# A fused Perceiver block on one core: bias rows added by vector engines, more expert tiles spilled, and three pieces of work moved

## The chip, the cores and the metric

One core of one Trainium2 chip. The metric is the device time of one execution, in microseconds (us), median of the runs shown. The engines are TensorE (PE; PEld is its weight load), VectorE (DVE), ScalarE (ACT), GpSimd (POOL) and the DMA engines, whose queues are fed here by SyncE (SP) and by POOL.

## The reference, cut to what matters

x is 512 tokens of 512 channels, the context 8192 keys of 512 channels. All is float32, with 16 heads of 32 channels.

```
h  = layernorm(x)
x  = x + softmax(q(h) k(ctx)^T / sqrt(32)) v(ctx) @ xWo + bo          # cross attention
h  = layernorm(x)
q, k = elu(h @ aWq + bq) + 1, elu(h @ aWk + bk) + 1;  v = h @ aWv + bv
x  = x + causal_linear_attention(q, k, v) @ aWo + bo                   # 4 chunks of 128 tokens
h  = layernorm(x)
p  = softmax(h @ router_w^T + router_b);  top 2 of 8 experts, weights normalised
x  = x + sum_k w_k * (h @ expert_weights[k])
```

None of the biases is zero. The three bias rows that the change treats are `bo` of the cross attention, `bv` of the linear attention and `bo` of the linear attention.

## The kernel before, in words

Every float32 product is made as three products of a high and a low part (high·high, high·low, low·high), each a matmul of one pass. The high part is a rounded copy that ACT writes; the low part is the difference, made by DVE, or by POOL for the weights of the last stage. The program has three stages, each a block with one hand-written list of instructions for each engine and semaphores between the lists; a stage begins when all engines have left the one before.

**project_context** makes keys and values of 16 blocks of 512 keys. Before the loop, block 0 is done by hand: DVE makes the keys' low parts (`keys_out`, L312), the low part of the next context block (`split_next`, L326), then the norm of x (`norm_on_vector`, L69 to L76), then copies two value tiles (`values_out`, L322). PE makes the values of block 0 (L410), then transposes the normed x (L437), for which it waits for `xn_ready`, and projects the queries (L444). ACT makes the square root of the norm (L271) after its own `split_next` and `values_out`. SP stores the keys of a block when both parts are there and then loads the context block after the next.

**attend** goes through 16 heads, and in each through 64 key tiles k in quads of four. PE makes the scores of a tile (L701), ACT the exponential (L838), PE the values of a few quads in bursts (L714), and between them, up to head 14, a first pass over the keys of a later head (L686, maxima by DVE, L767). Softmax denominators are sums over quads. A string gives each quad an owner: B is added by POOL (L802, `pool_sum`), D is added by a DMA that POOL issues ("fold", L791, `dma_sum`), P is summed by PE with a matrix of ones (L726). POOL goes through its quads in order; a fold also waits until the fold before it has landed. The ring of exponentials has 8 quads: quad q of the last head waits (`slot_free`) until quad q-8 of the same ring has been used by its owner. The denominators of head h-1 are finished inside head h, behind tile `DEN_AT` (30), in the last head behind tile `LAST_DEN_AT` (29): PE waits for the last fold, sums `dma_sum` (L736), waits for POOL, sums `pool_sum` (L740). The last head's own denominators come at the end of the stage. In the last head no first pass stands between the scores, and scores alternate over six banks.

**finish** is the rest. The denominators come back from DRAM (L978), DVE inverts them and copies four 16-row pieces into `rden` (L1356), PE spreads them (L1063), ACT and DVE scale the attention and split it (L1236, L1239, L1360, L1363). POOL meanwhile writes its constants (L994 to L1014) and then the low part of the first weight (`split_low`, L1020). There are 13 weights (five projections, eight experts) in a ring of three, each with a load by SP, `split_high` on ACT (L1220) and `split_low` on POOL. PE then runs, in this order: output projections of token tiles 0 and 1 (L1044), transposition of tile 0 (L1053), projection 2, transposition 1, linear values 0 (L1075), projection 3, transposition 2, values 1, transposition 3, values 2, values 3; queries and keys of the linear attention (L1102); transposition of the keys (L1108); the causal chunks with the second output projection among them; the router; and 32 expert tiles of 12 matmuls (L1182). Each projection and each linear value tile ends with one matmul that adds a bias row: `brow_ones` (33 rows) by `brow` (33 rows, row 0 the high and row 32 the low part of the bias; L1047 and L1077). DVE adds each projection to the residual `x4` and norms it (L1331 to L1342). In `both_parts` (L1394) DVE adds two SBUF tensors for each of the eight query and key tiles, right behind the next tile's `negative_part` (L1387).

The expert tiles use seven banks. Tile n needs the bank of tile n-7. The first `SPILL` tiles are copied by ACT to SBUF (`spill_out`, L1307), so a tile with n-7 < SPILL waits for that copy and every later one for DVE's weighted addition to `x4` (L1508), which can begin only when the routing coefficients are done (L1457 to L1499).

## Time and profile before

| | us |
|---|---|
| median of 3 runs (1414.28 to 1417.08) | 1415.77 |
| profiled execution, its device time | 1414.55 |
| its span in the trace | 1412.8 |
| PE busy | 1365.0 |
| POOL busy | 807.2 |
| DVE busy | 870.2 |
| ACT busy | 704.5 |

Times in rows are microseconds from the span's start; 1.75 us of the execution lie around the span. A busy PE is a PE with a matmul in its pipeline.

### The profile page before, as it was taken

What the parts mean: (1) busy time and instruction counts of PE and PEld (TensorE: products, weight loads), DVE (VectorE), ACT (ScalarE), POOL (GpSimd) and SP (SyncE); (2) the same over time, 40 slices, a digit from 0 to 9 for tenths busy, and PEclk for the clock granted to TensorE, in tenths of its full rate; (3) what the DMA queues carried; (4) which work ended last, traced back from release to release, by engine and by line L of the source; (5) the groups of instructions that cost most, each with busy time, mean ns of one, the idle gap of its engine ahead of it and who ended that gap; (6) DMA issues with size and microseconds to landing.
All of it is one profiled execution on the core that took longest, in us unless ns stands there. A gap on an engine that the chain in (4) does not pass through costs nothing. (4 is left out here: it accounts for less than half of the span.)

```text
span 1412.8 us, 19451 instructions
## 1 busy us (share of the span) xinstructions
PE 1365.0 (97%) x7222; PEld 906.5 (64%) x7222; DVE 870.2 (62%) x1358; ACT 704.5 (50%) x1280; POOL 807.2 (57%) x269
## 2 busy tenths in 40 slices
PE   8999999999989999999999999999999985988989
PEld 7678888888855555555555555556555432776777
DVE  5333434343478788788878787878788403456552
ACT  4222222122257677666766676667677763431310
POOL 4000000000039999999999999999999975321441
PEclk9999999999999999999999999999999998999999
DMA  8386665757458988898899888988898575300120
GB/s 277 108 256 197 193 212 182 227 168 239 140 161 196 198 205 201 194 223 189 203 196 215 188 203 194 218 194 198 198 212 189 120 142 161 119 31 1 52 68 30
DMA packets 110706, 243.64 MB, mean 172 GB/s; under 512 B 18017, under 2 KB 51041, under 8 KB 95138
## 3 DMA queue, kind: packets, MB, share of 16 engines
q1 hardware_dynamic: 99250, 159.74, 37.9%
q0 software_dynamic: 11376, 82.84, 29.4%
q8 instruction: 49, 0.80, 0.2%
q14 instruction: 31, 0.25, 0.1%
HBM read 99.39 MB, written 53.61 MB: 108 GB/s over the span
## 5 line engine op out<-in xcount | busy, mean ns | idle before, releaser
L802 POOL TENSOR_TENSOR pool_sum<-prob,pool_sum 128x2048 f32<-128x2048 f32 x140 | 670.2, 4787 | 402.6 <-PE out_ps L714 393.9
L767 DVE TENSOR_REDUCE parts<-pass 128x1 f32<-128x512 f32 x952 | 580.5, 680 | 132.1 <-PE pass L686 130.7
L838 ACT ACTIVATE prob<-score 128x512 f32<-128x512 f32 x868 | 441.8, 616 | 147.3 <-PE score L701 147.3
L701 PE MATMUL score<-qs,keys 97*128 97x512 f32 x993 | 404.6, 411 | 3.6 <-PEq L87 2.4
L686 PE MATMUL pass<-keys,qs 96*128 96x512 f32 x952 | 379.0, 398 | 0.0
L701 PEld LDWEIGHTS score<-qs,keys 97*128 97x128 f32 x993 | 187.7, 189 | 149.3 <-issue 90.7
L714 PE MATMUL out_ps<-prob,vh 128*32 128x512 f32 x1792 | 212.3, 597 | 0.9 <-ACT prob L838 0.9
L686 PEld LDWEIGHTS pass<-keys,qs 96*128 96x128 f32 x952 | 181.5, 191 | 38.5 <-issue 5.6
L247 ACT ACTIVATE khi<-proj,bk_sb 128x512 fp32r<-128x512 f32 x64 | 43.8, 690 | 216.5 <-PE proj L397 214.2
L312 DVE SCALAR_TENSOR_TENSOR klo<-proj,bk_sb,khi 128x512 fp32r<-128x512 f32 x64 | 47.8, 750 | 117.4 <-ACT khi L247 117.4
L714 PEld LDWEIGHTS out_ps<-prob,vh 128*32 128x32 f32 x1792 | 48.4, 109 | 107.7 <-issue 81.9
L1020 POOL TENSOR_TENSOR w_low<-w_raw,w_high 128x2048 fp32r<-128x2048 f32 x13 | 60.2, 4643 | 74.2 <-ACT w_high L1220 74.1
L410 PE MATMUL proj<-whi,chi 128*128 128x512 f32 x256 | 100.0, 391 | 0.3 <-ACT o_part L254 0.2
L410 PE MATMUL proj<-whi,clo 128*128 128x512 f32 x256 | 99.8, 390 | 0.0
L410 PE MATMUL proj<-wlo,chi 128*128 128x512 f32 x256 | 99.8, 390 | 0.0
L397 PE MATMUL proj<-clo,whi 128*128 128x512 f32 x240 | 94.3, 393 | 0.0
L397 PE MATMUL proj<-chi,wlo 128*128 128x512 f32 x240 | 93.9, 391 | 0.0
L397 PE MATMUL proj<-chi,whi 128*128 128x512 f32 x240 | 93.9, 391 | 0.0
L791 POOL DMA_DIRECT2D dma_sum<-prob x79 | 73.6, 931 | 29.6 <-ACT prob L838 21.2
L322 DVE COPY o_part<-proj 128x512 f32<-128x512 f32 x32 | 22.0, 691 | 80.4 <-PE proj L410 80.4
L410 PEld LDWEIGHTS proj<-whi,chi 128*128 128x128 f32 x256 | 48.1, 188 | 11.6 <-issue 0.8
L410 PEld LDWEIGHTS proj<-whi,clo 128*128 128x128 f32 x256 | 48.1, 188 | 10.2
(218 smaller groups left out, 1375.4 us busy)
## 6 DMA issues: line engine op xcount, KB each, us to landing
dma_sum<-prob POOLq DMA_DIRECT2D x79, 1024.0 KB, 9.3
keys<-keys_high SPq DMA_DIRECT2D x112, 256.0 KB, 4.8
keys_high<-khi SPq DMA_DIRECT2D x16, 1024.0 KB, 4.4
keys_low<-klo SPq DMA_DIRECT2D x16, 1024.0 KB, 7.8
values<-o_part SPq DMA_DIRECT2D x16, 1024.0 KB, 8.8
vh<-values SPq DMA_DIRECT2D x32, 512.0 KB, 7.3
o_part<-in_ctxT SPq DMA_DIRECT2D x15, 1024.0 KB, 10.8
keys<-keys_low SPq DMA_DIRECT2D x56, 256.0 KB, 4.5
```

The lines of the kernel that those rows point to most:

```text
L247: act.activation(khi[:, u, g, :], bank[g][:, :], ACT.Identity, bias=bk[:, g:g + 1]).then_inc(khi_done, 1)
L312: dve.scalar_tensor_tensor(klo[:, u, g, :], bank[g][:, :], bk[:, g:g + 1], khi[:, u, g, :].bitcast(F32), ALU.add, ALU.subtract).then_inc(k ...
L397: m = pe.matmul(bank[g][:, :], w[:, 0, c, g * P:(g + 1) * P], x[:, u, c, :], start=c == 0 and n == 0, stop=c == C - 1 and n == 2)
L410: m = pe.matmul(bank[4 + t % 2][:, :], x[:, u, c, t * P:(t + 1) * P], w[:, 1, c, :], start=c == 0 and n == 0, stop=c == C - 1 and n == 2)
L686: pe.matmul(pass1[n % UNIT_BANKS][:, :], qs[0:KS, h % 3, t * P:(t + 1) * P], keys[0:KS, u, c * 512:(c + 1) * 512], start=True, stop=True). ...
L701: pe.matmul(score_bank(h, k)[:, :], keys[0:KM, u, k * P:(k + 1) * P], qs[0:KM, h % 3, :], start=True, stop=True).then_inc(score_ready, 1)
L714: m = pe.matmul(out_ps[j * HD:(j + 1) * HD, :], vh[:, 4 * q + j, :], one(h, 4 * q + j), start=q == 0, stop=q == QUADS - 1)
L767: dve.tensor_reduce(parts[:, n % C, n // C:n // C + 1], pass1[n % UNIT_BANKS][:, :], AX.X, ALU.max).then_inc(part_done, 1)
L791: pool.dma_start(dma_sum[:, h % 2, :], four(h, q), accum_op=ALU.add).then_inc(dma_added[h % 2], 16)
L802: pool.tensor_tensor(total, four(h, q), total, ALU.add).then_inc(pool_added, 1)
L838: act.activation(one(h, k), score_bank(h, k)[:, :], ACT.Exp, scale=1.0 / math.sqrt(HD)).then_inc(exp_done, 1)
L1020: pool.tensor_tensor(wlo[:, w % RING], raw[:, w % RING], whi[:, w % RING].bitcast(F32), ALU.subtract).then_inc(w_lo, 1)
```

## The change

`SPILL` goes from 5 to 9 (tiles 6 to 8 to `att`, free once the linear attention's low parts are made), with the copies and the split of expert 3 in another order on ACT. The three bias rows are loaded once, spread over all partitions by the DMA. Two of them are added by POOL to all of `x4` (before the first addition of a projection, and after the first norm); the third is added by DVE when it copies the linear values out of PSUM, which ACT did before. The 12 bias matmuls, the split of the rows and two memsets go. In the last head, quad 12 goes from D to B and the denominators of head 14 come behind tile 37. In the projection stage the norm of x is in front of the first keys' low parts on DVE, and its root in front of `values_out` and `split_next` on ACT.

```diff
-LAST_TAIL_AT, LAST_DEN_AT = 5, 29
+LAST_TAIL_AT, LAST_DEN_AT = 5, 37
-LAST_OWNER = "DBBDBBDBPDBPDPPP"
+LAST_OWNER = "DBBDBBDBPDBPBPPP"
...
# project_context, ACT
-            step(0, 0, True, False)
+            keys_out(0, 0, 0, 0)
             act.wait_ge(var_ready, 1)
             act.activation(rstd[:, C:2 * C], rstd[:, 0:C], ACT.Sqrt).then_inc(std_ready, 1)
+            values_out(0, 4, True)
+            split_next(0, 0)
...
# project_context, DVE
+            dve.wait_ge(x_in, 16)
+            norm_on_vector(dve, link, xs, xs, stats, mv, rstd, var_ready, std_ready, xn_ready, 1)
             keys_out(0, 0, 0)
             split_next(0, 0)
-            dve.wait_ge(x_in, 16)
-            norm_on_vector(dve, link, xs, xs, stats, mv, rstd, var_ready, std_ready, xn_ready, 1)
             values_out(0, 4, True)
...
# finish
-    SPILL = 5
+    SPILL = 9
-        spill = [x[:, j, :] for x in (up, down, rec) for j in range(2)]
+        spill = [x[:, j, :] for x in (up, down, rec) for j in range(2)] + [att[:, j, :] for j in range(C)]
+        biases = sb("bias_rows_all", [P, 3, D])
...
# SP
-            sp.dma_start(rows[:, :, :], ins["bias_rows"]).then_inc(biases_in, 16)
+            sp.dma_start(biases[:, :, :], ins["bias_rows"].to_broadcast([P, 3, D])).then_inc(biases_in, 16)
...
# POOL
-            link(pool.memset(brow[:, :, :].bitcast(F32), 0.0))
-            link(pool.memset(brow_ones[:, :].bitcast(F32), 1.0))
...
-            for w in range(EXPERTS + 1):
+            def add_bias(row):
+
+                pool.tensor_tensor(x4[:, :, :], x4[:, :, :], biases[:, row, :].unsqueeze(1).to_broadcast([P, C, D]),
+                                   ALU.add).then_inc(x_biased, 1)
+
+            split_low(0)
+            pool.wait_ge(x_in, 16)
+            pool.wait_ge(biases_in, 64)
+            pool.wait_ge(alo_first, C)
+            add_bias(0)
+            for w in range(1, LINEAR_O):
+                split_low(w)
+            pool.wait_ge(xn_ready, C)
+            add_bias(2)
+            for w in range(LINEAR_O, EXPERTS + 1):
                 split_low(w)
...
# PE, out_projection (linear_values in the same way)
-                pe.wait_ge(rows_lo, 1)
-                pe.matmul(bank[b][:, :], brow_ones[:, :], brow[:, row, :], start=False, stop=True).then_inc(wo_ps, 1)
+                                      start=c == 0 and n == 0, stop=c == C - 1 and n == 2)
+                m.then_inc(wo_ps, 1)
...
# ACT
-            act.wait_ge(consts, CONSTS)
-            act.activation(brow[0:1, :, :], rows[:, :, :], ACT.Copy).then_inc(rows_hi, 1)
...
-            def values_out(t):
-                act.wait_ge(v_ps, t + 1)
-                act.activation(v[:, t, :], bank[4 + t][:, :], ACT.Copy).then_inc(v_ready, 1)
...
             def spill_out(n):
                 act.wait_ge(y_ps, n + 1)
-                act.activation(spill[n], bank[Y_BANKS[n]][:, :], ACT.Copy).then_inc(y_spilled, 1)
+                if n == 6:
+                    act.wait_ge(alo_ready, C)
+                act.activation(spill[n], bank[Y_BANKS[n % 7]][:, :], ACT.Copy).then_inc(y_spilled, 1)
...
             split_high(EXPERTS + 2, wo_ps, 2 * C)
-            for n in range(4, SPILL):
+            for n in (4, 5):
                 spill_out(n)
-            for e in range(3, E):
+            split_high(EXPERTS + 3, y_ps, tiles_until(0))
+            for n in range(6, SPILL):
+                spill_out(n)
+            for e in range(4, E):
                 split_high(EXPERTS + e, y_ps, tiles_until(e - 3))
...
# DVE, add
                 dve.wait_ge(wo_ps, C * n + t + 1)
+                if t == 0:
+                    dve.wait_ge(x_biased, n + 1)
                 dve.tensor_tensor(x4[:, t, :], bank[b][:, :], x4[:, t, :], ALU.add).then_inc(added, 1)
...
# DVE
-            dve.wait_ge(rows_hi, 1)
-            dve.tensor_tensor(brow[HD:BR, :, :], rows[:, :, :], brow[0:1, :, :].bitcast(F32), ALU.subtract).then_inc(rows_lo, 1)
             dve.wait_ge(router_hi, 1)
             dve.tensor_tensor(rwlo[:, :, :], rw[:, :, :], rwhi[:, :, :].bitcast(F32), ALU.subtract).then_inc(router_lo, 1)
-            dve.wait_ge(x_in, 16)
...
             transposed_low(3, 3, 0)
+            for t in range(C):
+                dve.wait_ge(v_ps, t + 1)
+                dve.tensor_tensor(v[:, t, :], bank[4 + t][:, :], biases[:, 1, :], ALU.add).then_inc(v_ready, 1)
```

## Rows read from the trace of the kernel before

**Rows 1.** The page's busy times: us, share of the span, instructions.

```profile
PE 1365.0 (97%) x7222; PEld 906.5 (64%) x7222; DVE 870.2 (62%) x1358; ACT 704.5 (50%) x1280; POOL 807.2 (57%) x269
```

**Rows 2.** Timeline of the first block: start us, us, engine, line, operation.

```profile
17.31 2.73 DVE L312 SCALAR_TENSOR_TENSOR klo<-proj,bk_sb,khi 128x512 fp32r<-128x512 f32 x4 [0.74 <-ACT khi L247]
...
20.77 2.29 DVE L326 TENSOR_TENSOR clo<-o_part,chi 128x2048 fp32r<-128x2048 f32 x1 [0.73 <-ACT chi L260]
...
22.98 2.87 DVE L69 BATCH_NORM_STATS2 stats<-o_part 128x6 f32<-128x512 f32 x4
...
27.41 1.91 DVE L76 TENSOR_SCALAR o_part<-o_part,mv,rstd 128x512 f32<-128x512 f32 x4
...
29.43 1.94 PE L437 MATMUL proj<-ident,o_part 128*128 128x128 f32 x16 [1.47 <-issue]
```

**Rows 3.** DMA issues of the first 60 us: KB each, median us to landing.

```profile
o_part<-in_x SPq DMA_DIRECT2D x1, 1024.0 KB, 8.8
```

**Rows 4.** Timeline of PE in the last head.

```profile
1136.43 1.94 PE L736 MATMUL pass<-dma_sum,ones 128*32 128x512 f32 x8 [2.82 <-DMA dma_sum<-prob]
...
1167.41 1.06 PE L736 MATMUL pass<-dma_sum,ones 128*32 128x512 f32 x8 [2.17 <-DMA dma_sum<-prob]
```

**Rows 5.** Timeline of ACT in the last head, tiles 30 to 32.

```profile
1142.07 1.57 ACT L838 ACTIVATE prob<-score 128x512 f32<-128x512 f32 x3 [1.51 <-PE score L701]
```

**Rows 6.** Timeline of POOL in the last head.

```profile
1144.70 0.86 POOL L791 DMA_DIRECT2D dma_sum<-prob  x1
...
1153.47 4.89 POOL L802 TENSOR_TENSOR pool_sum<-prob,pool_sum 128x2048 f32<-128x2048 f32 x1
1160.40 0.87 POOL L791 DMA_DIRECT2D dma_sum<-prob  x1 [2.04 <-DMA dma_sum<-prob]
```

**Rows 7.** Timeline of POOL at the start of the last stage.

```profile
1177.43 1.37 POOL L1003 MEMSET bias_split<- 33x1536 f32 x1
...
1182.83 4.51 POOL L1020 TENSOR_TENSOR w_low<-w_raw,w_high 128x2048 fp32r<-128x2048 f32 x1
```

**Rows 8.** Line 1356 on DVE: ns min/median/max, first and last start.

```profile
L1356 DVE COPY masked<-masked x4: 223/541/674, 1180.8 to 1182.6; 16x128 f32<-16x128 f32 x4
```

**Rows 9.** Chain of waits in the last stage: start us, us, what.

```profile
1192.88 4.41 PE fin L1044 x12
...
1201.31 0.59 PE fin L1053 x4
...
1204.65 0.43 PE fin L1047
...
1223.16 22.01 PE fin L1102 x96
...
1248.04 0.67 PE fin L1108 x4
```

**Rows 10.** Timeline of DVE in the last stage.

```profile
1240.41 2.98 DVE L1394 TENSOR_TENSOR o_part<-o_part,rec 128x512 f32<-128x512 f32 x1
...
1309.97 4.35 DVE L1342 TENSOR_SCALAR xn<-res,mv,rstd 128x512 f32<-128x512 f32 x1
...
1352.43 4.70 DVE L1508 SCALAR_TENSOR_TENSOR res<-fin,coef,res 128x512 f32<-128x512 f32 x7
```

**Rows 11.** Timeline of POOL in the last stage.

```profile
1216.70 13.76 POOL L1020 TENSOR_TENSOR w_low<-w_raw,w_high 128x2048 fp32r<-128x2048 f32 x3 [16.87 <-ACT w_high L1220]
1238.18 4.67 POOL L1020 TENSOR_TENSOR w_low<-w_raw,w_high 128x2048 fp32r<-128x2048 f32 x1 [7.72 <-ACT w_high L1220]
...
1309.44 4.60 POOL L1020 TENSOR_TENSOR w_low<-w_raw,w_high 128x2048 fp32r<-128x2048 f32 x1
```

**Rows 12.** Timeline of PE at expert tile 12.

```profile
1353.32 0.47 PE L1182 MATMUL fin<-w_high,xnT_high 128*128 128x512 f32 x1 [3.54 <-DVE res L1508]
```

**Rows 13.** Windows: PE, PEld, DVE, ACT, POOL busy (x), granted clock, DMA share, GB/s.

```profile
1353.20:1359.00 5.80, 5.68 (x18) 4.57 (x19) 4.68 (x7) 0.00 (x0) 3.76 (x1) 0.71 0.01 4
```

**Rows 14.** DMA issues of the last stage's first 28 us.

```profile
masked<-denominators SPq DMA_DIRECT2D x4, 32.0 KB, 4.9
```

More of the change, by code:

```diff
@@ L912, in finish @@
         cols = sb("bias_cols", [P, 3, C])
-        rows = masked[0:1, 0, 0:3, :]
-        BR = HD + 1
-        brow = sb("bias_split", [BR, 3, D], F32R)
-        brow_ones = sb("bias_ones", [BR, P], F32R)
+        biases = sb("bias_rows_all", [P, 3, D])
         rw = sb("router", [P, C, E])
@@ L937, in finish @@
         w_hi, w_lo = sem("w_hi"), sem("w_lo")
-        rows_hi, rows_lo, router_hi, router_lo = sem("rows_hi"), sem("rows_lo"), sem("router_hi"), sem("router_lo")
+        x_biased, router_hi, router_lo = sem("x_biased"), sem("router_hi"), sem("router_lo")
         vec_max = sem("vec_parallel")
@@ L955, in finish @@
         SPREAD = 1 + 4
-        CONSTS = SPREAD + 1 + 1 + 3 + 2 + 1
         block = ctx.enter_context(nc.Block())
@@ L1038, in _, with out_projection @@
             TERMS = ((0, 0), (0, 1), (1, 0))
-            def out_projection(t, b, w, row):
+            def out_projection(t, b, w):
                 for c in range(C):
                     for n, (i, j) in enumerate(TERMS):
-                        pe.matmul(bank[b][:, :], (ahi, alo)[i][:, c, tokens(t)], (whi, wlo)[j][:, w % RING, c, :],
-                                  start=c == 0 and n == 0, stop=False)
-                pe.wait_ge(rows_lo, 1)
-                pe.matmul(bank[b][:, :], brow_ones[:, :], brow[:, row, :], start=False, stop=True).then_inc(wo_ps, 1)
+                        m = pe.matmul(bank[b][:, :], (ahi, alo)[i][:, c, tokens(t)], (whi, wlo)[j][:, w % RING, c, :],
+                                      start=c == 0 and n == 0, stop=c == C - 1 and n == 2)
+                m.then_inc(wo_ps, 1)
             def transpose(t, b, n):
@@ L1074, in linear_values @@
                     for n, (i, j) in enumerate(TERMS):
-                        pe.matmul(bank[4 + t][:, :], (xhi, xlo)[i][:, c, tokens(t)], (whi, wlo)[j][:, LINEAR_V % RING, c, :],
-                                  start=c == 0 and n == 0, stop=False)
-                pe.matmul(bank[4 + t][:, :], brow_ones[:, :], brow[:, 1, :], start=False, stop=True).then_inc(v_ps, 1)
-            out_projection(0, 4, 0, 0)
-            out_projection(1, 5, 0, 0)
+                        m = pe.matmul(bank[4 + t][:, :], (xhi, xlo)[i][:, c, tokens(t)], (whi, wlo)[j][:, LINEAR_V % RING, c, :],
+                                      start=c == 0 and n == 0, stop=c == C - 1 and n == 2)
+                m.then_inc(v_ps, 1)
+            out_projection(0, 4, 0)
+            out_projection(1, 5, 0)
             transpose(0, 0, 0)
-            out_projection(2, 6, 0, 0)
+            out_projection(2, 6, 0)
             transpose(1, 1, 0)
             linear_values(0)
-            out_projection(3, 7, 0, 0)
+            out_projection(3, 7, 0)
             transpose(2, 2, 0)
@@ L1148, in linear_projection @@
                 pe.wait_ge(w_lo, LINEAR_O + 1)
-                out_projection(t, b, LINEAR_O, 2)
+                out_projection(t, b, LINEAR_O)
             causal_scores(0)
@@ L1248, in _ @@
             transposed(1, 1, 0)
-            def values_out(t):
-                act.wait_ge(v_ps, t + 1)
-                act.activation(v[:, t, :], bank[4 + t][:, :], ACT.Copy).then_inc(v_ready, 1)
-            values_out(0)
             root(3, 0)
@@ L1257, in _ @@
             split_high(LINEAR_Q)
-            values_out(1)
             transposed(3, 3, 0)
             split_high(LINEAR_K, wo_ps, C)
-            values_out(2)
-            values_out(3)
             split_high(LINEAR_O, v_ps, C)
```

## The prediction, made before the changed kernel was built or run

> **What bounds it now.** Read the page's busy times first: TensorE is busy 97% of the span [rows 1], so time goes only where PE stands still, runs at its lower clock, or has fewer matmuls. Next the timelines of PE, for gaps near the edits: 1.47 us in front of the transposed norm [rows 2], 2.82 and 2.17 us in front of sums of denominators [rows 4], 3.54 us in front of expert tile 12 [rows 12]. Then the chain of waits in the last stage: behind the start of the first projection (I call 1192.88 T0) it is nearly all PE [rows 9]. Last the timelines of DVE and POOL side by side, for DVE instructions longer than their kind: L1394, 0.68 alone, took 2.98 and ended with POOL's L1020; L1342, 0.55 alone, took 4.35 beside another one [rows 10, 11]; the four copies of L1356 took up to 0.67 for 0.22 [rows 8]. I read that as a lock: DVE with two SBUF inputs, or with a fast copy or scalar form, waits for the POOL instruction under way, and gets in at its end. DVE instructions that read PSUM don't wait: seven of L1508 ran at 0.67 each beside POOL [rows 10].
>
> **Projection stage: -1.5.** The normed x ends at 27.41+1.91 = 29.32, PE's last value product at 27.96. With the norm first, DVE starts it at 16.6 (x landed at 6.03+8.8 = 14.8 [rows 3]): 2.87 of statistics, some 1.5 of aggregation and root, 1.9 of scaling, ready near 22.9. Low parts follow, 2.73, to 25.6, the split 2.29 to 27.9, the two copies to 29.2 [rows 2]; the queries want the copies only after the transpositions and their evacuation, at 30.6. The root goes ahead of ACT's value copies, which then come at 20.8 and 22.5, before PE needs their banks (22.1, 24.8). So PE waits for nothing: -1.47, bounds 0 and -1.5. Queued behind: SP's eight stores of block 0 and its load of context block 2 leave 5.5 us later and land near 42; ACT wants that block at 45. PE stays busy up to the last head, so the gain carries.
>
> **Last head: -6.3.** PE stopped at 1133.61 for head 14's last fold [rows 4], and tile 30's exponential began at 1142.07 [rows 5]. Now PE goes on; ACT finishes tile 29 near 1136.0 and runs at 0.5 a tile to tile 37, 1140.1. Then denominators (1.9) and values (1.9) hold PE, and tile 38 begins near 1141.8, where it was 1142.07+8x0.5 = 1146.0: -4.2. At the end the fold of quad 12, issued at 1160.40, held PE until 1167.41 [rows 4, 6]. It becomes a POOL addition. POOL: fold 6 issued at 1144.70 lands after 7.0, fold 9 goes at 1151.7, then two additions of 4.89 [rows 6], done at 1162.1. PE arrives at 1165.24-4.2 = 1161.0 and needs 0.9 for `dma_sum`: a tie, the last sums start at 1162.1 instead of 1168.30. Ring: tile 56 (near 1152.5) waits for fold 6, landed 1151.7. Bounds -3 (POOL or the ring late) and -7.
>
> **Start of the last stage: +3.0.** POOL loses two memsets, 1.68 us with their gaps [rows 7]. Nothing waits for them, but L1020 now starts at 1181.15, not 1182.83, and DVE's four copies start at 1180.8 [rows 8]. In the trace one copy got in behind each short POOL instruction. Now one goes behind the mask, one behind the iota, and the third meets a POOL instruction of 4.51 [rows 7]: the last ends near 1185.9 instead of 1182.83. PE's spreading waits for all four, and everything up to T0 behind it. Bounds 0 and +3.3. ACT's 1.5 us and DVE's 1.75 us on the split rows end beside PE's wait or products: nothing.
>
> **T0 to the transposed keys: +2.0.** Removed are eight bias matmuls: the chain shows 0.43 for one [rows 9], and with the slower start of the group behind, 0.45 to 0.65, some 4.2 together. Added is POOL's sum over x4, as long as L1020 of the same shape, 4.6 (bounds 4.5 and 5): T0 to T0+4.6. DVE's first addition waits for it; the projection was to end at T0+4.45, so 0.2 late. Behind it on POOL is the low part of weight 1, to T0+9.25. Token tile 0 wants its L1342 at T0+6.95, a form that rows 10 show locked, so it ends at T0+9.55. PE, done with two projections at T0+7.2, stands for 2.4 us and transposes at T0+9.6, where it was 1201.31, T0+8.4. From there six bias matmuls are gone (-3.05), other waits tie, and L1102 starts at T0+28.5 (was T0+30.2). POOL's second sum makes its row of three [rows 11] one of four, T0+23.7 to T0+42.6 with DVE's entries. L1394 for tiles 0, 1 and 2 waits for its ends; DVE needs some 1.45 a tile against PE's 2.72 and catches up, but ACT splits expert 0 late (T0+47), so POOL's low part of it runs to T0+51.8, and behind that DVE needs 4.8 as it did behind 1242.85. The transposed keys start at T0+56.7, were at 1248.04, T0+55.2: +1.5. A new pause of 2.4 us on PE may bring the lower clock: after 3.54 us of pause the granted clock was 0.71 over 5.8 us, part of it at the 1.2 level, 1.7 us lost [rows 13]. I add 0.5. Bounds -4.2 (no lock bites) and +3.5. DVE's four value copies with bias take over ACT's, 0.7 each, beside L1102: nothing.
>
> **Linear attention: -1.9.** Four bias matmuls end projections on the chain, 0.43 to 0.6 each. The two in front of DVE's additions are fully on it. Bounds -1.5 and -2.4.
>
> **Expert tiles: -5.4.** Tile 12 waited 3.7 us from its predecessor's end for DVE's sixth addition [rows 12], and the low clock took 1.7 more [rows 13]. With nine spilled, tiles 12 to 15 wait for ACT copies of tiles 5 to 8, long made. Tile 16 needs the tenth addition, in the old times at 1360.5. The coefficients are ready near 1349.2; ACT's later split of expert 4 frees DVE early from the lock once and takes it again. Five additions at 0.67, then the low part of expert 5 starts at 1352 and holds the SBUF-fed ones to 1357; five more end at 1360.4: a tie. Bounds -2.5 and -5.5. ACT's wait for `alo_ready` is old by then. This rests on additions fed from SBUF being locked, for which no row is direct. The Trainium skill, "SBUF — State Buffer", section "Who interferes with whom", says that a DVE instruction with two SBUF inputs contends with a GpSimd instruction that reads SBUF; without that the tenth addition would be there 4 us early, and the sum the same -5.4.
>
> **Sum.** -1.5 -6.3 +3.0 +2.0 -1.9 -5.4 = -10.1, made against the profiled execution, 1414.55, which is 1.2 under the median; it gives 1404.5 there and 1415.8-10.1 = 1405.7 for the median. The row DMA grows from 6 to 768 KB ahead of x and two weights in SP's queue; at the megabyte per some 3 us that this queue moves when full, their landings shift by 2 to 3 us, all with more room.
>
> **Rivals.**
> The locks bite in neither place: then -1.5 -6.3 -4.2 -1.9 -5.4 = -19.3, 1396.5. For: the copies miss by 0.4 us only, and POOL's spans are rough. Against: every long DVE instruction of the last stage ends with a POOL one. Chance 0.12. One of the two is missed: 1399 to 1402.5, chance 0.15.
> Tile 16 waits: the lock comes one addition earlier or the coefficients later, 1 to 2 us, and the clock falls again, 1.7: 1408.5 to 1411. For: the tie above; by the page's rule that the later one blocks fully, a single missed entry costs 4.6. Chance 0.15.
> The last head gives only its first gap or less, since POOL or the ring sets the end (POOL falls behind by each fold it waits for): -2 to -3, 1409 to 1410. Chance 0.05.
> Slower: the spread row load is slow. The denominators' four small loads took 4.9 each [rows 14], some 128 KB in 6 us; at such a rate 768 KB take 36 us and land near 1211, while ACT's first copy, at 1185 before, waits for all four small loads. Then all behind it shifts by some 23 more: near 1429. It turns to slower when it lands after 1200. For: a load that reads one row 128 times is nowhere in the trace. Against: pieces are 2 KB or more, as the weights'. Chance 0.03.
>
> **Numbers.** The forecast has chance 0.50, with its own range 1402.5 to 1409 (the unknown pieces: the last head, one low-clock stretch). Leaving out the first rival's end and the slow load, 1398 to 1411 holds 8 in 10. A measurement here can tell 0.2%, 2.8 us: faster 0.93 (all but the last rival and a few mishaps on one side), same 0.04, slower 0.03.
>
> **What would show it.** Right: no idle of PE at L437; L736 of head 14 without wait and the last one behind POOL; L1356 with one copy of 4 us or more; L1342 of token tile 0 near 2.6 us and a pause of PE of 2.4 us at the first L1053; L1394 long three or four times; no pause at tile 12. Wrong: L1356 short and T0 not later relative to the stage's start; PE waiting at tile 16; `biases_in` as what ACT waits for. If the transposed keys start before T0+54, the lock is priced too high.

## The result, and the profile after

The changed kernel takes 1406.09 us (median of 4 runs, 1404.14 to 1406.53) against 1415.86 for the kernel before (4 runs): ratio 0.9927, 95% interval 0.9904 to 0.995. The forecast was 1405.7. The profiled execution took 1406.53 us (span 1404.8) where that of before took 1414.55: 8.0 us less, with 10.1 forecast between these two. The sums per stage below are between the profiled executions, since only they show stages.

The busy times on the page of the changed kernel, which answer to [rows 1]:

```profile
PE 1360.3 (97%) x7210; PEld 906.8 (65%) x7210; DVE 883.2 (63%) x1361; ACT 702.9 (50%) x1279; POOL 819.6 (58%) x269
```

PE has 12 matmuls and 4.7 us of work less, DVE and POOL 13 and 12 us more. Now the places of the edits, in order of time.

**Projection.** Timeline of DVE, then of PE, in the first block (start us, us, engine, line, operation), against [rows 2]:

```profile
16.83 2.87 DVE L69 BATCH_NORM_STATS2 stats<-o_part 128x6 f32<-128x512 f32 x4
...
21.26 1.92 DVE L76 TENSOR_SCALAR o_part<-o_part,mv,rstd 128x512 f32<-128x512 f32 x4
```

```profile
27.98 1.91 PE L439 MATMUL proj<-ident,o_part 128*128 128x128 f32 x16
```

The norm is ready at 23.18 (22.9 forecast) and PE transposes at 27.98 with no idle in front: 1.45 us earlier. At the first product of the first pass the gain is 1.3 (400.4 for 401.7); at its last one, in head 14, 0.9 is left (1112.3 for 1113.2), though the instructions between are the same. This point moved between 1110.5 and 1116.0 over the profiles of this study.

**Last head.** Timelines of PE, ACT and POOL, against [rows 4], [rows 5] and [rows 6]:

```profile
1136.63 1.07 PE L738 MATMUL pass<-dma_sum,ones 128*32 128x512 f32 x8
...
1159.78 1.04 PE L738 MATMUL pass<-dma_sum,ones 128*32 128x512 f32 x8
1161.82 1.06 PE L742 MATMUL pass<-pool_sum,ones 128*32 128x512 f32 x8 [1.00 <-POOL pool_sum L804]
```

```profile
1140.74 0.60 ACT L840 ACTIVATE prob<-score 128x512 f32<-128x512 f32 x1 [1.17 <-PE score L703]
```

```profile
1144.09 0.88 POOL L793 DMA_DIRECT2D dma_sum<-prob  x1
...
1151.61 0.87 POOL L793 DMA_DIRECT2D dma_sum<-prob  x1 [2.02 <-ACT prob L840]
1152.22 9.54 POOL L804 TENSOR_TENSOR pool_sum<-prob,pool_sum 128x2048 f32<-128x2048 f32 x2
...
1166.23 0.53 POOL L992 MEMSET masked<- 128x512 f32 x1 [4.46 <-POOLq L539]
```

Neither sum of the folds waits, and the last one waits 1.00 us for POOL, which ends at 1161.76. The profile puts the 2.02 us in front of the fold of 1151.61 down to an exponential, but those of its quad were done by 1141.8. What came last is the landing of the fold before it: 7.5 us lie between the two issues, as between the two in the kernel before (1152.86 and 1160.40), where the profile names that DMA. From the last product of the first pass to the last sums it is 49.5 us, was 55.1: -5.6. To the first memset of the last stage it is 53.9, was 59.0: -5.1. That memset (1166.23) is the zero of all stage times below.

**Start of the last stage.** Timelines of DVE and POOL, against [rows 7] and [rows 8]:

```profile
1174.65 5.35 DVE L1362 COPY masked<-masked 16x128 f32<-16x128 f32 x4
...
1194.20 0.69 DVE L1337 TENSOR_TENSOR res<-fin,res 128x512 f32<-128x512 f32 x1 [4.78 <-POOL res L1020]
...
1196.50 2.40 DVE L1348 TENSOR_SCALAR xn<-res,mv,rstd 128x512 f32<-128x512 f32 x1
```

```profile
1175.17 4.49 POOL L1016 TENSOR_TENSOR w_low<-w_raw,w_high 128x2048 fp32r<-128x2048 f32 x1
1189.48 4.61 POOL L1020 TENSOR_TENSOR res<-res,bias_rows_all 128x2048 f32<-128x2048 f32 x1 [9.82 <-DVE att_low L1369]
1194.02 4.59 POOL L1016 TENSOR_TENSOR w_low<-w_raw,w_high 128x2048 fp32r<-128x2048 f32 x1
...
1223.51 4.67 POOL L1020 TENSOR_TENSOR res<-res,bias_rows_all 128x2048 f32<-128x2048 f32 x1
```

The four copies take 5.35 together and end at 1180.00: three take 0.22 to 0.30, and the third takes 4.51 and ends with POOL's low part of weight 0 (1179.66). Further down the first sum ends at 1194.09, the first addition follows it (1194.20), and the normalized tile, 0.55 us alone, takes 2.40 and ends after the low part of weight 1 (1198.61). PE stood 2.24 us for it (PE timeline below).

**To the transposed keys.** L1401 on DVE, against [rows 10]; then PE:

```profile
1225.55 3.17 DVE L1401 TENSOR_TENSOR o_part<-o_part,rec 128x512 f32<-128x512 f32 x1
...
1229.50 4.25 DVE L1401 TENSOR_TENSOR o_part<-o_part,rec 128x512 f32<-128x512 f32 x1
...
1238.85 4.01 DVE L1401 TENSOR_TENSOR o_part<-o_part,rec 128x512 f32<-128x512 f32 x1 [1.33 <-ACT o_part L1269]
```

```profile
1198.95 0.66 PE L1062 MATMUL fin<-ident,xn 128*128 128x128 f32 x4 [2.24 <-DVE xn L1348]
...
1247.27 1.12 PE L1117 MATMUL fin<-ident,o_part 128*128 128x128 f32 x4 [0.32 <-DVE o_part L1401]
```

Behind the pause of 2.24 us the clock fell. The next twelve matmuls on the chain of the changed kernel, then the same twelve before the change and in experiment 1, whose pause was 1.50 us; then a window of the changed kernel (length; PE, PEld, DVE, ACT, POOL busy; granted clock; DMA share, GB/s):

```profile
1199.61 4.34 PE fin L1054 x12
```

```profile
1201.89 2.75 PE fin L1044 x12
```

```profile
1198.70 2.76 PE fin L1056 x12
```

```profile
1201.00:1203.00 2.00, 2.00 (x6) 1.52 (x5) 1.20 (x3) 0.35 (x1) 0.00 (x0) 0.50 1.05 397
```

The four blocks of transpositions (L1117) begin at 1242.92, 1244.38, 1245.83 and 1247.27, each behind a half of DVE; the last takes 1.12 us where [rows 9] had 0.67. Windows around them (columns as above):

```profile
1240.00:1246.00 6.00, 2.89 (x15) 1.72 (x14) 5.56 (x5) 2.00 (x4) 2.31 (x1) 0.89 0.33 124
1246.00:1252.00 6.00, 4.99 (x28) 4.19 (x29) 2.67 (x4) 3.30 (x4) 0.00 (x0) 0.50 0.14 54
1252.00:1258.00 6.00, 5.22 (x75) 4.69 (x77) 2.07 (x3) 0.00 (x0) 0.00 (x0) 0.50 0.00 0
```

PE had 2.89 us of work in the 6 us up to 1246, and then ran 12 us at the 1.2 GHz level (0.50), though busy for 83 and 87% of them.

**Linear attention.** Chains of waits, before and after: the start of the second chunk's sums, and the twelve matmuls of a later output projection.

```profile
1262.00 0.70 PE fin L1133 x16
...
1302.87 4.34 PE fin L1044 x12
```

```profile
1264.26 0.64 PE fin L1142 x16
...
1302.78 2.77 PE fin L1054 x12
```

From the last block of transpositions to those sums it is 17.0 us, was 14.0.

**Expert tiles.** DVE and POOL, then the chain of waits, against [rows 10], [rows 12] and [rows 13]:

```profile
1341.60 4.67 DVE L1504 TENSOR_TENSOR coef<-coef,small 128x32 f32<-128x32 f32 x2
...
1347.87 1.41 DVE L1515 SCALAR_TENSOR_TENSOR res<-down,coef,res 128x512 f32<-128x512 f32 x2
1349.19 5.75 DVE L1515 SCALAR_TENSOR_TENSOR res<-rec,coef,res 128x512 f32<-128x512 f32 x2
...
1356.85 5.35 DVE L1515 SCALAR_TENSOR_TENSOR res<-fin,coef,res 128x512 f32<-128x512 f32 x8
```

```profile
1349.26 5.13 POOL L1016 TENSOR_TENSOR w_low<-w_raw,w_high 128x2048 fp32r<-128x2048 f32 x1 [3.14 <-ACT w_high L1229]
```

```profile
1327.90 73.70 PE fin L1191 x324
```

324 matmuls, 27 tiles, run in 73.70 us without a pause. At 2.73 us a tile, tile 16 (the twelfth of the 27) starts near 1357.9; its bank is read out by the first of the eight PSUM-fed additions, which ends near 1357.5. The tie of the forecast came out with some 0.4 us to spare. The row of two SBUF-fed additions (out of `rec`) that took 5.75 beside POOL's low part, where the two out of `down` ahead of it took 1.41, is the direct row of the lock that was missing before. The Trainium skill, "SBUF — State Buffer", section "Who interferes with whom", gives this for a DVE instruction with two SBUF inputs beside a GpSimd instruction that reads SBUF; the eight PSUM-fed ones, 0.67 each, agree too.

Where the time went, in us after the stage's first memset ("copies end" is the end of the last copy into `rden`; T0 the end of DVE's four attention low parts, 0.06 us in front of the first matmul of the first output projection wherever that waits for nothing else; "keys", "logits" and "end" are the starts of the last block of transpositions of kk, of the logits' maximum and of the last addition):

| kernel | copies end | T0 | keys | logits | end |
|---|---|---|---|---|---|
| before | 10.66 | 20.63 | 75.84 | 158.33 | 237.47 |
| after | 13.77 | 23.08 | 81.04 | 161.71 | 235.40 |

Adding up: -0.9 at the first pass's last product, -5.1 from there to the stage's start, -2.1 in the stage, which makes -8.0 at the last addition before rounding.

### The profile page after: what moved, and what is told of

It is laid out like the page before. It is cut to its first block and busy times, and to the rows that moved or that the text cites. A ratio compares the mean times of both kernels' runs of the same rounds, so it can differ in the third digit from the quotient of the medians.

```text
span 1404.8 us, 19432 instructions
## 1 busy us (share of the span) xinstructions
PE 1360.3 (97%) x7210; PEld 906.8 (65%) x7210; DVE 883.2 (63%) x1361; ACT 702.9 (50%) x1279; POOL 819.6 (58%) x269
## 5 line engine op out<-in xcount | busy, mean ns | idle before, releaser
L804 POOL TENSOR_TENSOR pool_sum<-prob,pool_sum 128x2048 f32<-128x2048 f32 x141 | 674.8, 4786 | 401.4 <-PE out_ps L716 392.5
L412 PEld LDWEIGHTS proj<-wlo,chi 128*128 128x128 f32 x256 | 48.1, 188 | 10.2
```

Of the source, the lines that this page charges most:

```text
L412: m = pe.matmul(bank[4 + t % 2][:, :], x[:, u, c, t * P:(t + 1) * P], w[:, 1, c, :], start=c == 0 and n == 0, stop=c == C - 1 and n == 2)
L804: pool.tensor_tensor(total, four(h, q), total, ALU.add).then_inc(pool_added, 1)
```

## The experiments

Every kernel but two was timed in rounds against the kernel before; diffs are against the changed kernel. The profiled execution of each gives its stage times (same columns as above):

| kernel | copies end | T0 | keys | logits | end | median us (runs) |
|---|---|---|---|---|---|---|
| memsets back | 10.68 | 20.92 | 77.23 | 159.11 | 232.80 | 1405.71 (6) |
| first sum early | 17.96 | 28.16 | 83.20 | 165.21 | 238.89 | 1409.83 (10) |
| second sum late | 14.28 | 24.56 | 81.01 | 162.76 | 236.45 | 1405.81 (6) |
| three moved | 9.56 | 21.22 | 75.89 | 156.49 | 230.18 | 1403.08 (4) |
| five spilled | 13.85 | 23.30 | 81.22 | 161.91 | 240.97 | 1411.22 (10) |
| low parts wait for halves | 9.47 | 21.15 | 72.55 | 151.57 | 225.25 | 1397.86 (4) |
| the same kernel again | 10.02 | 25.93 | 77.66 | 159.44 | 233.13 | 1405.15 (6) |
| weight 1 behind attention | 9.62 | 21.28 | 72.87 | 152.01 | 225.67 | 1397.94 (6) |
| sum behind attention too | 9.47 | 19.62 | 72.75 | 153.13 | 226.79 | 1397.76 (5) |
| norm behind | 13.77 | 23.96 | 80.29 | 162.09 | 235.79 | 1406.02 (4) |

**1. The two memsets back.** The lock on the copies should go when POOL's first low part starts later.

```diff
+            link(pool.memset(xn[0:HD + 1, 0:3, :], 0.0))
+            link(pool.memset(xn[0:HD + 1, 3, 0:P], 1.0))
             link(pool.memset(diag[:, :, :], 1.0))
```

> The changed kernel with two POOL memsets of the old sizes (33x1536 and 33x128) put back in front of the constants of the last stage; they write a tensor that is overwritten later. Lock theory: POOL's low part of the first weight starts 1.7 us later, the four copies into rden slip between short POOL instructions again, the last ends some 10.7 us after the stage's first memset instead of 13.8, and more work on POOL makes the kernel 2.5 to 3 us faster (about 1403). Rival (the copies are late because the denominators land later, or the memsets were only in the way): the long copy stays, and the time is the same or up to 1.7 us longer.

DVE in this kernel:

```profile
1176.36 1.81 DVE L1364 COPY masked<-masked 16x128 f32<-16x128 f32 x4
```

Memsets that nothing reads bring the copies from 5.35 to 1.81 us, T0 forward by 2.2 and the end of the stage by 2.6. That is the cause of the +3.0 term. The 2.5 to 3 us expected of the whole did not show in the timing: the median (0.9919, interval 0.9892 to 0.9945) doesn't part from the changed kernel's. In a single profile the stage is 2.6 shorter, and the whole is not measured that finely.

**2. The first sum right behind the first low part.**

```diff
-            pool.wait_ge(alo_first, C)
             add_bias(0)
```

> The changed kernel without POOL's wait for the attention's low parts in front of its first sum over x4. Lock theory: the sum runs under the spreading, from about 1180 to 1184.5, the low part of weight 1 starts when ACT has its high part (near 1190.3) and ends near 1195, before the scaling of token tile 0 wants the port; that scaling takes 0.55 instead of 2.40 and PE's pause in front of the first transposition (near 1197 to 1199) goes: the queries' projection starts 2.5 us earlier. If the gain carries, the kernel is 2 to 3 us faster; the wait of the key transpositions for DVE moves with the whole. Rival (PE's pause has another cause): scaling short or not, PE still waits and the time is within 0.5 us.

Chain of this kernel, and POOL:

```profile
1175.57 4.52 DVE masked L1361
1180.12 4.44 DVE masked L1361
```

```profile
1175.52 4.49 POOL L1016 TENSOR_TENSOR w_low<-w_raw,w_high 128x2048 fp32r<-128x2048 f32 x1
1179.97 4.49 POOL L1020 TENSOR_TENSOR res<-res,bias_rows_all 128x2048 f32<-128x2048 f32 x1
```

The gain hoped for is missed, though PE's pause in front of the first transposition went from 2.24 to 0.19 us as expected: 0.995 against the kernel before (interval 0.9932 to 0.9967), and its lowest run of ten, 1407.48, is above the highest of the changed kernel, 1406.53. Between two POOL operations in a row one waiting copy gets in, and only one; the fourth copy now waits for the sum as well, so T0 comes 5.1 later. The lock is the one forecast; this expectation had not counted how many POOL operations the copies would meet.

**3. The second sum behind the low part of expert 0.**

```diff
-            pool.wait_ge(xn_ready, C)
-            add_bias(2)
             for w in range(LINEAR_O, EXPERTS + 1):
                 split_low(w)
+            pool.wait_ge(xn_ready, C)
+            add_bias(2)
```

> The changed kernel with POOL's second sum over x4 behind the low part of expert 0, where POOL has nothing to do for 25 us. Lock theory: the additions of query and key halves on DVE (4.25 and 4.01 now) lose at least one long wait, the key transpositions start 1 to 2 us earlier, PE's pause of 6 us in front of them shrinks, and with it perhaps the low clock behind it (all of 1245 to 1258 at 0.50 now, 2.6 us more than before the change): 1 to 4 us faster. Rival (PE's pause there is set by ACT's late split of expert 0 alone): less than 0.7 us.

DVE:

```profile
1237.67 2.98 DVE L1401 TENSOR_TENSOR o_part<-o_part,rec 128x512 f32<-128x512 f32 x1
...
1241.43 4.19 DVE L1401 TENSOR_TENSOR o_part<-o_part,rec 128x512 f32<-128x512 f32 x1
```

The 4.25 of the second half goes, and a 4.19 comes at the sixth, since the sum now lies there (POOL, 1240.07 to 1245.07). From T0 to the keys it is 56.45 for 57.96, but the move is not the reason: PE's pause in front of the first transposition was 1.48 us here, and the clock did not fall behind it. Nor did it in the profiles of experiments 1 and 8, where the sum stands in its old place, the pause was 1.5 and the keys also come 56.3 behind T0. T0 itself came 1.5 later in this execution; nothing is gained, where 1 to 4 us were expected.

**4. All three.** POOL waits for the copies before its first low part, the first sum goes early, the second late.

```diff
+            pool.wait_ge(rden_ready, C)
             split_low(0)
...
-            pool.wait_ge(alo_first, C)
             add_bias(0)
...
-            pool.wait_ge(xn_ready, C)
-            add_bias(2)
             for w in range(LINEAR_O, EXPERTS + 1):
                 split_low(w)
+            pool.wait_ge(xn_ready, C)
+            add_bias(2)
```

> The changed kernel with the first sum early, the second late, and the first low part behind the copies into rden (POOL waits for rden_ready). Lock theory: the three gains nearly add up, 6 to 9 us, 1397 to 1400: the last copy ends within 10.5 us of the stage's first memset, no pause in front of the first transposition, transposed keys near T0+53. Rival (the gains overlap in one later wait): no better than the best single one, 1402 to 1403.

The copies end at 9.56 and the stage 5.2 earlier than in the changed kernel (0.989, interval 0.9846 to 0.9933); its halves are long in the same places as in experiment 3. The keys come at T0+54.7, not near T0+53, and the 6 to 9 us expected came out as 3 in the median.

**5. Five tiles spilled as before**, with the old order of copies and splits on ACT.

```diff
-    SPILL = 9
+    SPILL = 5
```

> The changed kernel with five spilled tiles and ACT's order of before. Theory of the spill: tile 12 waits 3.5 us again and 1.7 us of low clock follow, 5.4 us slower than the changed kernel, all of it between the logits and the last addition (79.1 us there instead of 73.7). Rival (tile 12's wait was due to coefficients that are late for another reason, and the changed kernel's other edits moved them): less than 2 us.

PE:

```profile
1350.49 0.77 PE L1191 MATMUL fin<-w_high,xnT_high 128*128 128x512 f32 x1 [3.58 <-DVE res L1512]
```

The pause of [rows 12] is back. From logits to the end it is 79.06 us for 73.69: the nine tiles bring 5.4 here, and the medians differ by 5.1 (by 3.8 when each is taken against the kernel before in its own rounds).

**6. and 7. One edit of the last head each.** First the denominators back at tile 29, then quad 12 back at D.

```diff
-LAST_TAIL_AT, LAST_DEN_AT = 5, 37
+LAST_TAIL_AT, LAST_DEN_AT = 5, 29
```

> The changed kernel with the denominators of head 14 behind tile 29 again. Theory: PE waits about 2.8 us for head 14's last fold and loses clock, tile 38's exponential starts 4 to 5 us later against the last first-pass product of head 14's stretch; at the end PE, not POOL, is late, and the last head is 3.5 to 4.5 us longer. Rival (POOL's chain sets the end of the last head whatever PE does): the last sums start at most 1 us later.

```diff
-LAST_OWNER = "DBBDBBDBPDBPBPPP"
+LAST_OWNER = "DBBDBBDBPDBPDPPP"
```

> The changed kernel with quad 12 of the last head summed by the DMA again. Theory: the fold of quad 12 must wait until that of quad 9 has landed (about 7 us after its issue) and lands 7 us after its own, so PE waits for it and the last sums start 4 to 5 us later than in the changed kernel. Rival (with PE ahead since the later denominators, the fold has time): less than 1.5 us later.

PE of the first, then of the second:

```profile
1133.95 1.93 PE L738 MATMUL pass<-dma_sum,ones 128*32 128x512 f32 x8 [2.46 <-DMA dma_sum<-prob]
```

```profile
1165.13 1.94 PE L738 MATMUL pass<-dma_sum,ones 128*32 128x512 f32 x8 [5.70 <-DMA dma_sum<-prob]
```

From the last product of the first pass to the last sums: 55.1 us before, 52.5 with the quad alone changed (experiment 6), 55.0 with the denominators alone changed (experiment 7), 49.5 with both. The later denominators alone bring nothing to the end: PE reaches the last fold earlier and waits 5.70 for it in place of 2.17. With the quad moved too, they bring 3.0. One execution each (1408.13 and 1412.14 us in all).

**8. The norm behind the keys' low parts again** (the projection stage's order of before; ACT's root goes back behind its value copies in the same way, not shown).

```diff
+            keys_out(0, 0, 0)
+            split_next(0, 0)
             dve.wait_ge(x_in, 16)
             norm_on_vector(dve, link, xs, xs, stats, mv, rstd, var_ready, std_ready, xn_ready, 1)
-            keys_out(0, 0, 0)
-            split_next(0, 0)
```

> The changed kernel with the norm of x behind the first keys' low parts again. Theory: PE waits 1.4 to 1.5 us in front of the transposed norm, the first pass starts that much later (401.8 us instead of 400.1 to 400.6), and nothing later gives it back: 1.5 us slower in the trace, near the noise of the timing. Rival (the projection stage makes it up, since its loads came 5 us later in the changed kernel): the first pass starts within 0.5 us of the changed kernel's.

PE:

```profile
29.35 1.94 PE L437 MATMUL proj<-ident,o_part 128*128 128x128 f32 x16 [1.01 <-issue]
```

PE idles 1.0 us in front of the transpositions and the heads begin at 401.4 for 400.4. The median, 1406.02, is the changed kernel's: a gain of 1 us is seen in the trace and lost in the timing.

**9. POOL's low parts of weights 4 and 5 behind eight halves.** As experiment 4, but the low parts of weights 4 and 5 wait until DVE has done its eight halves, and the second sum follows them.

```diff
-            pool.wait_ge(xn_ready, C)
-            add_bias(2)
+            pool.wait_ge(qk_ready, 2 * C)
             for w in range(LINEAR_O, EXPERTS + 1):
                 split_low(w)
+            add_bias(2)
```

> As the kernel with three moved, but POOL makes the low parts of weight 4 and of expert 0 and then its second sum only once DVE has added all eight query and key halves. Lock theory: each of the eight additions takes 0.68 to 0.7 us, the key transpositions start about 2.9 us after PE's last query and key product instead of 6, 3.4 us earlier than in the kernel with three moved, counted from the stage's first memset (75.9 there). If the long pause of PE is also what brought the low clock of the causal scores (12 us at 0.50), a further 2 to 3 us come back: last addition of the stage at 224 to 227 us from its first memset (230.2 there, 235.4 in the changed kernel). Rival (ACT and the ring of two halves limit DVE, not the lock): additions short, but the transpositions less than 1.5 us earlier; or the low clock comes all the same, with the last addition near 227.

1397.86 us (1396.2 to 1400.79), 0.9865, interval 0.9834 to 0.9897. All eight halves take 0.68 or 0.69; the keys come at 72.55, 3.3 us before the kernel before and 8.5 before the changed one; the low parts of weights 4 and 5 begin 72.6 us after the stage's first memset, the first of them 10.7 later than in the changed kernel, and the chain does not wait for them. The low clock did not go: it was 0.50 from 1244 to 1248, behind the keys, in place of the 12 us.

**10. The same kernel again**, on another chip and in more rounds.

> The kernel in which POOL waits for the halves, once more and timed in five rounds. It should again be faster than the changed kernel (1406.1): 1396 to 1400, a ratio to the kernel before of 0.986 to 0.989. Its last stage from the first memset to the last addition should again be 225.2 us, whatever the stages before take. Rival (its first timing was a good draw of the heads' stage, which varies by some 4 us between executions with the same instructions): 1401 to 1404.

1405.15 us (1397.95 to 1405.82), 0.9903, interval 0.988 to 0.9925: one run of six lies where the four of experiment 9 were. The last addition, expected at 225.2 again, came at 233.13. Chain of its profiled execution, and POOL:

```profile
1184.23 2.40 DVE att_low L1369
...
1187.04 6.31 DVE att_low L1369 x3
```

```profile
1182.03 4.54 POOL L1020 TENSOR_TENSOR res<-res,bias_rows_all 128x2048 f32<-128x2048 f32 x1
1187.95 4.84 POOL L1016 TENSOR_TENSOR w_low<-w_raw,w_high 128x2048 fp32r<-128x2048 f32 x1 [1.38 <-ACT w_high L1229]
```

The copies end at 10.02, as planned; the time is lost right behind. DVE's four attention low parts, fed from SBUF, took 3.94 in experiment 9 and 9.19 here, held first by the sum and then by the low part of weight 1. In experiment 9 that one began at 1187.04, when the four were nearly done (1183.24 to 1187.18), and held only the unneeded split of the router. So the early first sum has a second place where it costs. Of the 7.9 us in which the two profiles differ at the end, this is 4.8, at T0. Another 2.8 came in the linear attention, though all eight halves were short here too: 1.4 in the first two chunks (granted clock 0.50 from 1246 to 1252), and most of the rest in an output projection whose twelve matmuls took 1.6 us longer. That the side which starts first holds the other to its end is also what the Trainium skill says ("SBUF — State Buffer", "Who interferes with whom": issue order decides who blocks); this pair of executions agrees.

**11. and 12. Weight 1 behind the attention low parts; and the sum behind them too.** Both start from the kernel of 9.

```diff
             add_bias(0)
+            pool.wait_ge(alo_first, C)
             for w in range(1, LINEAR_O):
```

> The kernel of the two runs before (the first low part behind the copies, its sum at once, GpSimd's four last low parts behind eight halves), with one wait more: GpSimd takes the low part of weight 1 only behind VectorE's four attention low parts. The same kernel had given 1397.86 and 1405.15 us, and in the slower profile the four attention low parts of VectorE took 2.40 and 6.31 (for three) us where they had taken about 3.3 together, with GpSimd's sum at 1182.03 to 1186.57 and its low part of weight 1 from 1187.95 beside them. If two GpSimd operations in a row beside them cost the difference, only the first of the four can now be held: the first output projection starts at 21.0 to 24.0 us after the stage's first memset in place of 25.9, the transpositions of the keys' side at 72.5 to 75.5, the last addition at 225 to 229, and the median is at 1396 to 1400 us. If the sum alone is what holds them, the projection starts at 24 to 26 and the median stays at 1402 to 1406.

```diff
+            pool.wait_ge(alo_first, C)
             add_bias(0)
             for w in range(1, LINEAR_O):
```

> As the run beside it, but the first sum too waits for VectorE's four attention low parts (as the changed kernel has it), so no GpSimd operation but the low part of weight 0 lies beside them. The four take 2.7 us together and the first output projection starts at 20.6 to 21.5 us after the first memset. The price is at the first addition: the sum (4.6 us) then ends some 5 to 6 us behind the low parts, and the first normalized tile comes 2 to 3 us later than with the sum ahead. The last addition is expected at 226 to 230 us and the median at 1397 to 1402. If the sum's lateness cost nothing (the projection's 96 matmuls cover it), the last addition is at 225 and the median equals the lower of the two medians of the earlier kernel; if it costs its whole 5 us, at 230 to 232 and the median at 1403.

DVE of the first, then of the second:

```profile
1184.85 3.68 DVE L1370 SCALAR_TENSOR_TENSOR att_low<-att,bias_cols,att_high 128x512 fp32r<-128x512 f32 x4
```

```profile
1180.90 2.74 DVE L1370 SCALAR_TENSOR_TENSOR att_low<-att,bias_cols,att_high 128x512 fp32r<-128x512 f32 x4
...
1191.32 1.90 DVE L1349 TENSOR_SCALAR xn<-res,mv,rstd 128x512 f32<-128x512 f32 x1
```

1397.94 us (1395.06 to 1401.09; 0.9872, 0.9851 to 0.9893) and 1397.76 (1395.67 to 1399.85; 0.987, 0.9848 to 0.9891). For the first, T0 (21.28), the keys (72.87), the end (225.67) and the median are where they were expected if two operations in a row are the cost, not where the sum alone would put them. For the second the end and the median are in their ranges, T0 came 1.0 earlier than its own. The second kernel gains 1.7 at T0 on the first and gives it back at the first normalized tile, 1.90 for 0.55, as the changed kernel did. No run of the eleven came near 1405 (highest 1401.09). But these two and the kernels of 9 and 10 ran on three chips, and 9 had no run near 1405 either; that the added wait is what keeps 1405 away is likely by the mechanism and not proved by a comparison side by side.

## Why the prediction was right or wrong

The total is 0.4 us off in the median; between the profiled executions 8.0 of the 10.1 us came. So the median fits better than the steps, and part of that is luck: the profiled execution before lies 1.3 us under its median and that of after 0.4 above. By its steps:

- **Projection, -1.5:** -1.45 at the transposition, -1.3 at the first head. Right in size and mechanism. That it "carries" is not settled: the heads' stage varies more than that.
- **Last head, -6.3:** -5.6 at the last sums, -5.1 at the stage's start. The mis-sized term is the POOL chain: fold 9 went at 1151.61, which is 1152.5 in the time of before, not 1151.7. Fold 6 went 0.3 later than before the change, and fold 9 went 7.5 us behind it, where the forecast had 7.0. Tile 38's exponential came at 1140.74 (in the time of before 1141.6; 1141.8 forecast), so the PE side was right. The text splits the term as -4.2 for the denominators and the rest for the quad. Taken alone the denominators bring 0 (experiment 7) and the quad -2.6 (experiment 6); only the sum stands. The last 0.5 went behind the sums: from the store of the last denominators to the next stage it is 2.7 us (1163.57 to 1166.23), was 2.2 (1170.03 to 1172.20).
- **Start of the stage, +3.0:** the copies end 3.1 later by the lock forecast, undone by experiment 1. At T0 it is 2.45.
- **T0 to the keys, +2.0:** measured +2.75, so +5.2 for the two steps where +5.0 was forecast. Inside, PE's pause for the first normalized tile was 2.24 (2.4 forecast), its transposition at T0+9.6, as forecast; tile 2's half was not held, as it began after POOL's row had ended (1233.19). Three halves are long; three or four were named. The mis-sized part is the clock, for which 0.5 was put aside at this pause: the next twelve matmuls took 4.34 us for 2.76, 1.6 more. The queries' projection then began at T0+29.8, where T0+28.5 was forecast, and POOL's row and the low part of expert 0 came some 1.2 later with it. Four profiles had a pause of 2.2 us there (the changed kernel's and those of experiments 5, 6 and 7), these long matmuls and the keys at T0+57.9; three had a pause of 1.5 (experiments 1, 3 and 8), short ones and the keys at T0+56.3 to 56.5. One reading was off too: behind the end of the low part at 1242.85 the rows give 5.2 us to the transposed keys, not 4.8; here it was 5.0.
- **Linear attention, -1.9:** measured -1.8 (80.7 us for 82.5), but made of other parts, so the match is chance. The four bias matmuls were 0.43 to 0.45 each on the chain of before, 1.8 together. The low clock of the 12 us around the keys was in no term and cost 3.0 in the first two chunks (17.0 us for 14.0). And 3.1 came back where only the kernel before ran at the low level: in the third chunk's sums (8.2 us for 6.7 on the chain) and in twelve matmuls of an output projection (4.34 for 2.77). Why the clock fell at the keys is not shown. In every profile with three long halves it fell in front of the keys; but the kernel of experiments 9 and 10, whose halves were short, took 79.0 us for this stretch once and 81.8 once, and that of experiment 11 took 79.1.
- **Expert tiles, -5.4:** -5.45 by the chain, -5.4 by undoing it. No pause at tile 16, with 0.4 us to spare.
- **The rivals:** that the locks bite in neither place fell with the profile. What it was worth, 1396.5, is close to what the kernels of experiments 9, 11 and 12 reach (1397.8 to 1397.9) by moving POOL's work away. Tile 16 didn't wait, and in the last head the quad paid by itself and the later denominators only with it. The spread row load held nothing up: what POOL's first sum waited for was DVE's last attention low part (9.82 us, row of 1189.48).

**What stays open:** why the heads' stage, with the same instructions, ends between 1110.5 and 1116.0; what sets how long the clock stays low around the keys, which moves the stage by up to 3 us; and whether the kernels of 11 and 12 are free of the 1405 us of experiment 10 on every chip.

## What to carry to other kernels

Before bias work is moved from PE to GpSimd, list the DVE instructions with two SBUF inputs (or with fast copies) that will lie beside it, and place GpSimd's long operations where DVE reads PSUM or idles. A wait that starts GpSimd later costs nothing where its result is wanted late: the bias edit as made put the logits 3.4 us later than before (161.71 for 158.33), the same edit with GpSimd's operations placed so put them 6.8 and 6.3 earlier (151.57 and 152.01, experiments 9 and 11), but 1.1 later in experiment 10 (159.44), where the first sum came in the way. Undo edits one at a time, and also in pairs: two edits ahead of one last wait (a fold, a sum) have no share each.

## What the runs showed of the hardware

- Between two GpSimd operations in a row one waiting DVE instruction gets in. A copy of 16x128, 0.22 us alone, took 4.5 behind each of two such operations; the four SBUF-fed attention low parts took 2.74 alone and 9.19 beside a sum and a low part.
- The operation that starts first keeps the other out. Between the two profiles of the kernel of experiment 9, in stage time, the sum ended 0.5 us later (19.16 for 18.62) and the low part of weight 1 began 0.5 earlier (20.54 for 21.01); that 1 us became 4.8 us at T0. The kernel's ten runs lie at 1396 to 1401 and at 1403 to 1406; that each run outside the two profiles went one way or the other for this reason is likely, not shown.
- Behind a pause of PE of 2.24 us the granted clock was 0.50 from 1201 to 1203, and twelve matmuls took 4.34 us for 2.76; four profiles show this (those of the changed kernel and of experiments 5, 6 and 7), and four with a pause of 1.5 us at the same place do not (experiments 1, 3, 8 and 12).
- After a 6 us stretch in which PE had 2.89 us of work, the granted clock stayed at 0.50 for 12 us with PE busy over 80%. In both profiles of the kernel of experiment 9, PE had 2.65 us of work in the 4 us in front of the keys; one then had 0.71 and 0.73 in two windows of 6 us (1240 to 1252), the other 0.50 and 0.64 (1246 to 1258).
- A fold of 1 MB that GpSimd issues and PE needs lets PE go on 7.0 us later: 1158.12 to 1165.13 in the second kernel of experiments 6 and 7, 1160.40 to 1167.41 before [rows 4, 6]. The next fold, which waits for the landing of the one before it, was issued 7.5 us behind it (1144.09 to 1151.61).
